# A recommendation kernel: the last relus, sums and scalings of two tiles in another order and split

### What does this kernel compute?

```python
def _L0_rec_ref(x, Ws, bs):            # x: [B, 16, 256]
    xk = x
    outs = []
    for i in range(3):
        z = jnp.einsum('bfe,bge->bfge', x, xk).reshape(B_, F_ * F_, E_)
        z = jnp.swapaxes(z, 1, 2)
        z = jnp.einsum('bcl,oc->bol', z, Ws[i]) + bs[i][None, :, None]
        z = jnp.sum(jax.nn.relu(z), axis=-1)
        outs.append(z)
        xk = jnp.broadcast_to(z[:, :, None], (B_, F_, E_))
    return jnp.concatenate(outs, axis=1)
...
h = jnp.concatenate([z, dense_ctx], axis=1)
h = jnp.maximum(h @ W_top1 + b_top1, 0.0)
h = jnp.maximum(h @ W_top2 + b_top2, 0.0)
y = h @ W_top3
```

### What does the change do?

The first half of tile 6's layer 2 is scaled in two pieces. Of its second half ScalarE takes the first sum (`SUMMED`), and VectorE begins at the second. In `finish` ScalarE's last relu of tile 6 stands between the two groups of tile 7's layer-2 sums, and tile 7's `copy_h` stands ahead of `copy_score` of tile 6. ScalarE scales five columns of layer 2 instead of four in the tiles before the late ones. In tile 1 GpSimd multiplies one feature less in the last step, and VectorE one more. TensorE's idle matmuls (`keep_busy`) behind `top2` of tile 6 go from 5 to 2, with 2 more behind `top3`. The remaining edits count the semaphores for this.

```diff
--- before.py
+++ after.py
@@ -54,7 +54,7 @@
 
 POOL_G_FIRST = [0] * STEPS
 POOL_G = [[0, 0, 1, 1, 1, 1, 2, 2], [0, 0, 1, 1, 1, 1, 2, 1]]
-POOL_G_SECOND = [0, 0, 1, 1, 1, 1, 1, 2]
+POOL_G_SECOND = [0, 0, 1, 1, 1, 1, 1, 1]
 POOL_G_LAST = [0, 1, 2, 3, 3, 3, 3, 3]
 
 GATHERED_AT = [[], [], [0], [1, 2], [3], [4], [5], [6]]
@@ -73,12 +73,13 @@
 
 
 SHARED = 6
+SUMMED = 1
 POOL_PIECE = F // 4
 
 SPLIT = 3
 
 
-DVE_Z = [14, 12]
+DVE_Z = [14, 11]
 
 
 def pool_features(t, parity):
@@ -227,17 +228,20 @@
         def scaled(t, layer, half, i):
 
 
-            if is_last(t):
-                return 4 * t - 1 + 2 * (layer - 1) + (2 if i >= F // 4 else 1)
+            if pooled(t, layer):
+                return 4 * t + 2 * (layer - 1) + (2 if i >= F // 4 else 1)
             return 4 * t + 2 * (layer - 1) + half + 1
 
         def sums_done(t, layer):
 
 
 
-            if is_last(t):
-                return 4 * t + layer - 1
-            return 4 * t + 2 * layer - (1 if pooled(t, layer) else 0)
+            return 4 * t + (layer if is_last(t) else 2 * layer)
+
+        def pieces_pooled(t, layer, i):
+
+
+            return F // 2 // POOL_PIECE * (2 * late_count(t) + layer - 2) + i // POOL_PIECE + 1
 
         def pooled(t, layer):
 
@@ -533,7 +537,9 @@
                     act.wait_ge(y_scaled, 2 * t + layer)
                 for i in range(first, end):
 
-                    if i == first or is_last(t) and half == 0 and i == F // 4:
+                    if half == 1 and pooled(t, layer):
+                        act.wait_ge(y_pooled, pieces_pooled(t, layer, i))
+                    elif i == first or pooled(t, layer) and i == F // 4:
                         act.wait_ge(y_ready, scaled(t, layer, half, i))
                     o = layer * F + half * (F // 2) + i
                     y_o = y_of(t, layer)[:, half, i, :, :].rearrange("p g f -> p (g f)")
@@ -642,16 +648,18 @@
                 sum_layer(t - 1, other, 2, 0, end=F // 4, whole=False)
                 copy_p(t)
                 sum_layer(t - 1, other, 2, 0, first=F // 4)
+                sum_layer(t - 1, other, 2, 1, end=SUMMED)
                 sum_layer(t, parity, 1, 0, end=F // 4, whole=False)
                 relu_hid2(t - 2)
                 copy_h(t - 1)
                 sum_layer(t, parity, 1, 0, first=F // 4)
                 relu_hid1(t - 1)
-                sum_layer(t, parity, 2, 0)
+                sum_layer(t, parity, 2, 0, end=F // 4, whole=False)
+                relu_hid2(t - 1)
+                sum_layer(t, parity, 2, 0, first=F // 4)
                 copy_score(t - 2)
-                relu_hid2(t - 1)
+                copy_h(t)
                 copy_score(t - 1)
-                copy_h(t)
                 relu_hid1(t)
                 relu_hid2(t)
                 copy_score(t)
@@ -739,7 +747,7 @@
                     if is_late(t):
 
                         dve.wait_ge(y_shared, 2 * late_count(t) + 1)
-                if is_last(t) and half == 0:
+                if pooled(t, layer) and half == 0:
                     pieces = [(0, F // 4), (F // 4, F // 4)]
                 else:
                     pieces = [(0, F // 2)]
@@ -764,8 +772,7 @@
                 for i in range(first, end):
                     if pooled(t, layer) and (i == first or i % POOL_PIECE == 0):
 
-                        dve.wait_ge(y_pooled, F // 2 // POOL_PIECE * (2 * late_count(t) + layer - 2)
-                                    + i // POOL_PIECE + 1)
+                        dve.wait_ge(y_pooled, pieces_pooled(t, layer, i))
                     o = layer * F + F // 2 + i
                     y_o = y_of(t, layer)[:, 1, i, :, :].rearrange("p g f -> p (g f)")
                     last = dve.scalar_tensor_tensor(out=y_o, in0=y_o, scalar=bias_all[:, o:o + 1],
@@ -807,7 +814,7 @@
                 scale_layer(t - 1, other, 1, 1)
                 share_layer(t - 1, other, 1)
                 scale_layer(t - 1, other, 2, 0)
-                share_layer(t - 1, other, 2, 0, POOL_PIECE)
+                share_layer(t - 1, other, 2, SUMMED, POOL_PIECE)
                 copy_z0_part(t)
                 share_layer(t - 1, other, 2, POOL_PIECE, POOL_PIECE + 2)
                 copy_z0(t, parity)
@@ -922,7 +929,7 @@
 
                 pe.wait_ge(pt_copied, t + 1)
 
-                need(pe, y_ready, 4 * t - 1 if is_last(t) else 4 * t)
+                need(pe, y_ready, 4 * t)
                 by_group = p_ps[:, :, :, :].rearrange("p l o (c i) -> p c (l o) i", i=4)
                 for i in range(4):
                     last = pe.transpose(by_group[:, :, :, i], pt[:, i * P:(i + 1) * P], ident[:, :])
@@ -1058,8 +1065,9 @@
                 top1(t - 1)
                 top3(t - 2)
                 top2(t - 1)
-                keep_busy(5)
+                keep_busy(2)
                 top3(t - 1)
+                keep_busy(2)
                 turn_h(t, parity, t)
                 top1(t)
                 top2(t)
```

### What does the profiler show before the change?

How to read it: one execution, slowest core, us unless ns; L and a number is a source line. 1 busy time by engine, 2 the same in 40 slices (tenths; PEclk the granted TensorE clock), 3 DMA queues, 4 the chain that set the end, 5 groups by cost and what they waited for, 6 DMA issues and landing times.

```text
span 301.8 us, 5742 instructions
## 1 busy us (share of the span) xinstructions
PE 238.8 (79%) x2127; PEld 111.3 (37%) x2127; DVE 279.2 (93%) x170; ACT 239.2 (79%) x728; POOL 249.1 (83%) x191
## 2 busy tenths in 40 slices
PE   0548987698877798787888798698997798899776
PEld 0422333332332235332463245322462145433664
DVE  0599999979999999999999999999899999999990
ACT  1323526249996989989999989988899989998994
POOL 6777789889888988889888898889889899994750
PEclk9999999889979999999999999997999999999999
DMA  3533331222132112322132112321222110000000
GB/s 87 168 105 106 104 91 37 73 75 66 35 90 70 55 37 70 90 57 68 54 89 70 45 45 73 88 55 53 72 72 71 55 51 2 2 2 2 1 2 1
DMA packets 9309, 18.02 MB, mean 60 GB/s; under 512 B 4553, under 2 KB 5121, under 8 KB 9282
## 3 DMA queue, kind: packets, MB, share of 16 engines
q0 software_dynamic: 6144, 16.79, 19.4%
q1 hardware_dynamic: 3138, 0.87, 1.4%
HBM read 17.64 MB, written 0.00 MB: 58 GB/s over the span
## 4 chain that ended last, share of the span: by engine, by line
ACT 30%; PE 25%; POOL 16%; DVE 13%; issue 12%; DMA 3%; DVEq 0%; ACTq 0%; POOLq 0%
PE acc L873 18%; ACT y L540 13%; POOL rows L355 12%; DVE prod L709 5%; DVE y L751 4%; POOL prod L370 4%; ACT xt L464 4%; DVE prod L712 3%; ACT relu L483 3%; ACT prod L540 3%; DMA rows<-in_tbl,idx 3%; PE x_ps L847 2%; ACT diag L473 2%; ACT y L527 2%; ACT hid L554 1%
## 5 line engine op out<-in xcount | busy, mean ns | idle before, releaser
L709 DVE TENSOR_TENSOR prod<-xt,x_ps 128x1024 f32<-128x1024 f32 (+11 forms) x48 | 157.3, 3324 | 1.9 <-ACT xt L464 1.9
L355 POOL DMA_INDIRECT rows<-in_tbl,idx x128 | 123.0, 961 | 33.9 <-issue 30.9
L873 PE MATMUL acc<-prod,w 128*32 128x512 f32 x896 | 112.5, 620 | 30.1 <-ACT relu L483 10.8
L540 ACT ACTIVATE y<-y,bias_all 128x256 f32<-128x256 f32 x210 | 103.7, 502 | 1.2 <-DVE y L751 1.2
L847 PE MATMUL x_ps<-ident,rows 128*128 128x128 f32 x256 | 43.3, 303 | 19.8 <-DMA rows<-in_tbl,idx 17.5
L873 PEld LDWEIGHTS acc<-prod,w 128*32 128x32 f32 x896 | 27.8, 111 | 83.1 <-issue 72.7
L464 ACT COPY xt<-x_ps 128x512 f32<-128x512 f32 x64 | 36.6, 584 | 27.3 <-PE x_ps L847 27.3
L751 DVE TENSOR_TENSOR y<-p_ps,h 128x1792 f32<-128x1792 f32 (+2 forms) x27 | 52.1, 1931 | 4.0 <-ACT y L540 2.2
L712 DVE TENSOR_TENSOR prod<-xt,x_ps 128x3072 f32<-128x3072 f32 (+3 forms) x16 | 54.5, 3446 | 0.0
L847 PEld LDWEIGHTS x_ps<-ident,rows 128*128 128x128 f32 x256 | 30.5, 153 | 46.6 <-issue 35.4
L483 ACT ACTIVATE relu<-acc,bias_bank 128x512 f32<-128x512 f32 (+1 forms) x40 | 26.0, 654 | 20.6 <-PE acc L873 20.6
(11 more groups left out here) (84 smaller groups left out, 170.8 us busy)
## 6 DMA issues: line engine op xcount, KB each, us to landing
rows<-in_tbl,idx POOLq DMA_INDIRECT x128, 2.8
w<-in_W_top SPq DMA_DIRECT2D x1, 512.0 KB
idx<-in_ids SPq DMA_DIRECT2D x8, 8.0 KB, 1.8
w<-in_W_top SPq DMA_DIRECT2D x1, 128.0 KB
h<-in_dense_ctx SPq DMA_DIRECT2D x8, 8.0 KB, 1.7
w_rows<-in_L_rec_Ws SPq DMA_DIRECT2D x1, 48.0 KB
bias_all<-in_L_rec_bs SPq DMA_DIRECT2D x1, 24.0 KB
vec_rows<-in_b_top SPq DMA_DIRECT2D x1, 2.0 KB
```

The source lines that it names most:

```text
L355: pool.indirect_dma_start(out=rows[:, f, :], out_offset=None, in_=tables[f], in_offset=bass.IndirectOffsetOnAxis(ap=idx[:, parity, f:f + 1 ...
L540: last = act.activation(y_o, y_o, ACT.Relu, bias=bias_all[:, o:o + 1], accum_out=h[:, parity, o:o + 1])
L709: dve.tensor_tensor(out_, a, b, ALU.mult).then_inc(dve_mult, 1)
L873: last = pe.matmul(acc[ACC_OF_BANK[k]][32 * c:32 * c + 32, 0:cols], weights[:, half, :], groups[c][:, :, half * P:(half + 1) * P], start=( ...
```

### How long did it take before?

| what | value |
|---|---|
| median of 3 runs | 302.5 us (302.03 to 302.8) |
| the profiled execution | 303.63 us, span 301.8 us |
| VectorE (DVE) busy | 279.2 us, 93% |
| GpSimd (POOL) busy | 249.1 us, 83% |
| ScalarE (ACT) busy | 239.2 us, 79% |
| TensorE (PE) busy | 238.8 us, 79% |
| granted clock, mean | 0.983 |

### What was expected?

The prediction took VectorE to bound the middle and a chain across four engines the tail: 302.5 - 1.05 (middle) - 0.75 (tail) = 300.7 us, range 299.8 to 302.0.

### What happened to the run time?

Change in run time: -0.42%.

| kernel | median | lowest to highest | ratio to before, 95% interval |
|---|---|---|---|
| before, 22 runs | 304.12 us | 302.01 to 305.1 | |
| changed, 22 runs | 302.37 us | 300.84 to 303.48 | 0.9958 (0.9938 to 0.9978) |

The changed kernel is faster by 0.42%, which is 1.3 us of 304.12 (0.7 to 1.9); the two medians are 1.75 us apart. The three runs of before that the forecast started from, 302.03 to 302.8, are among its nine lowest; the 22 runs lie in groups near 302.0, 302.7, 304.1 and 305.0. The profiled execution of the changed kernel took 301.17 us with a span of 299.4 us, against 301.8 us before.

The account below looks back on a forecast made before the run.

Parts of the forecast that it names:

- the tail's, 0.75 us: From 277 us: splitting tile 6's layer-2 scaling and moving its last relu amid the sums bring h's copy 0.75 us earlier.
- VectorE as the bound: Middle of the run: VectorE, busy 33.00 of 33.00 us in 135 to 168 us, sets the pace; ScalarE 31.92.
- tile 1 as a loss: Tile 1: VectorE takes over 512 elements from GpSimd and pays 0.55 us.
- A column is worth 0.13 us a half, 1.6 us in all.: Layer 2 of tiles 0 to 5: twelve halves, each 0.13 us shorter per column, save VectorE 1.6 us.
- The rival that the forecast priced at 303.5 us: Middle: ScalarE, with six more columns, becomes the bound and feeds VectorE late, about 303.5 us; chance of slower 0.09.
- the copy at 293.8: Tail: tile 7's h is copied at 293.8 instead of 295.58, 1.8 us earlier, 1.05 of which is the middle's.

Follow-up runs that it names:

- the tail alone: Changed kernel with both constants put back (ScalarE four columns of layer 2, GpSimd two features in tile 1's last step): 303.68 us, ratio 1.001.
- both constants of the middle with the old tail: Kernel before with two edits alone, five columns of layer 2 on ScalarE and one feature less for GpSimd in tile 1: 301.52 us, ratio 0.994.

### Why the forecast named the right direction and the wrong causes

The kernel before had a median of 302.5 us in three runs; the forecast was 300.7 us (299.8 to 302.0). Measured were 302.37 us against 304.12 us before, a ratio of 0.9958 (0.9938 to 0.9978). The medians are 1.75 us apart and the forecast's terms add up to 1.8, but that nearness is luck: one term had the wrong sign, and the tail's, 0.75 us, was not there in the runs. What put the time outside the range is the base; what failed in the mechanism is VectorE as the bound, and with it tile 1 as a loss. **The main cause of the gain is the one term that the forecast booked as a loss: GpSimd multiplies one feature less in tile 1.** That constant alone, in the kernel before, gave a ratio of 0.9931 (0.9898 to 0.9963). The five kernels measured with it ran at 0.9931 to 0.9971 with intervals clear of 1. The two measured without it, the changed kernel with this constant put back, at 0.9988 (0.9959 to 1.0018), and with the fifth column put back too, at 1.001 (0.9983 to 1.0037), cannot be told from the kernel before. The traces explain a part of the size: up to 115 us the constant brings VectorE forward by about 0.7 us, the lowest runs are 1.0 us apart, and the ratio stands for 2.1 us (1.1 to 3.1). In the pair of traces the rest is a wait of 1.19 us at 218 us of the kernel before, behind a fall of TensorE's granted clock; whether the constant makes such falls rarer stays open.

- **"VectorE bounds", read from a stretch in the middle (33.00 of 33.00 us busy).** It held there, not in tiles 1 and 2, where it matters, and not at 218 us. In the kernel before VectorE waited 0.45 us at 81 us, 0.58 at 115 and 1.19 at 218 us for ScalarE's sums. The second wait was set by GpSimd: its multiply ended just before TensorE's round at 91.50, TensorE's rounds released ScalarE's relu at 110.05, and the sums behind that released VectorE. With tile 1's constant alone these came at 90.22 and 108.76, and VectorE's scaling came at 114.77 instead of 115.67, without a wait.
- **"Tile 1 costs VectorE 0.55 us."** The instruction did grow by 0.53 us (6.61 to 7.14), but the sign of the step was wrong. The wait at 81 us took up most of it, and GpSimd, 1.11 us lighter there (a multiply of 1.30 instead of 2.41 us), brought forward what waited for it. The Trainium skill, "GPSIMD Engine Reference", section "Elementwise — side-by-side cycle accounting", has GpSimd at about half of VectorE's speed for an addition of two tensors of 2048 numbers (4497 against 2293 ns). This case's traces agree for products: GpSimd took 4.59 us for 2048 numbers and VectorE 2.28. So VectorE pays 0.53 us for the 1.11 us that GpSimd is spared.
- **"A column is worth 0.13 us a half, 1.6 us in all."** The half shrank by 0.14 us, but the saving was kept only where VectorE did not wait for ScalarE. With tile 1's constant in both kernels and the old tail, the one with the fifth column needed 143.23 us from 121 to 264 us and the one without it 144.42: 1.19 us kept. Elsewhere it became a wait. Without tile 1's constant VectorE waited 1.25 us for ScalarE at 115 us instead of 0.56, and started at 115.46 instead of 115.52. In the changed kernel waits of 0.16 and 0.27 us came up at 114 and 148 us that the kernel without the column does not have, and one of 1.60 us at 217 us, after the granted clock had fallen to 0.77 in 205 to 210 us. In runs the column made no difference that is clear of the noise: ratios of 0.9958 with it and 0.9959 without in the new tail, 0.994 and 0.9931 in the old. The rival that the forecast priced at 303.5 us, ScalarE as the one that feeds VectorE late, is thus half true: it ate a part of the gain and did not make the kernel slower.
- **"The tail brings 0.75 us."** At full clock it brought 0.48: from the start of tile 6's layer 2 to the copy of tile 7's h, 17.92 instead of 18.40 us. The forecast had the copy at 293.8; it came at 293.14, because the changed kernel was ahead by 1.96 us at the start of the tail and not by 1.05. Of these 1.96 us, 0.65 was there before the first instruction that the change alters, so what the middle brought in this pair of traces is 1.31. Behind the copy nothing changed (6.22 and 6.26 us to the end), as forecast. What the forecast left out is TensorE's clock. In three of the five profiled executions with the new tail (one of the five with the relu back in its old place) the granted clock was 0.50 (1.2 GHz) at 288 to 291 us; the stretch from tile 6's layer 2 to the copy then took 19.88 to 20.23 us. The relu that was moved amid the sums makes the sums depend on TensorE's second product, which ends at 289.98 at full clock, 0.16 us before the relu starts, and takes 3.78 instead of 2.05 us at the low clock. In the old order one fall was traced, and it lasted 3 to 4 us instead of over 6; it cost 0.57 us (18.96 against 18.39). In the runs, the tail alone gave 1.001 (0.9983 to 1.0037), and both constants of the middle with the old tail 0.994 (0.9914 to 0.9967), a median of 301.52 us: 0.85 below the full change, though the intervals overlap. So the new tail brought nothing in the runs, and may have cost something.
- **The base.** The sum started from 302.5 us, the median of three runs; over 22 runs the same kernel has 304.12, in groups up to 3 us apart. That alone puts the measured time 1.6 us above what the same gain from 302.5 would give, and out of the range. The range had been drawn for errors in the gain only.

The Trainium skill, "TensorE: Matmul & The Clock Gate", section "What's actually happening", says that a gate sets the array's clock to one of two levels by how busy TensorE has been of late. The traces agree on the levels (0.50 and 1.00 of 2.4 GHz). With nearly the same work ahead of it the clock fell in the execution with the tail alone and not in the changed kernel's: TensorE was busy 1.68 of 3 us in 285 to 288 us in the first and 1.69 in the second, and 13.61 and 13.10 of 15 us ahead of that.

Several things stay open. Whether the new tail makes the fall more frequent or longer is one: the clock fell in three of five profiled executions with it, for over 6 us each time, and in one of three with the old tail, for 3 to 4 us, too few to say. Whether more of the idle matmuls ahead would hold the clock up was not tried. With the tail alone the clock fell between 287 and 288 us, ahead of the place where their number was cut for tile 6 (292.28), so the cut there did not start it. With the relu put back behind the sums in the changed kernel, the highest run stayed at 303.48 us; where these runs come from is not settled either.

### What carries over to other kernels?

An engine that is busy 100% in the middle of a run is not shown to bound the first tiles. Follow its waits there back over two or three engines: work taken from it ahead of such a wait lengthens the wait, and work taken from the engine at the head of the chain brings forward all that waits for it. Compare two traces from the first instruction that the change alters, because a lead that is there already is not the change's. Before an instruction that waits for TensorE is put among others that the end depends on, see that its slack is larger than what that product loses at half the clock. And where executions of one kernel lie in groups up to 3 us apart, a base of three runs says little of the absolute time.

### What did the runs show of the hardware?

One kernel's executions lie in groups: the kernel before had runs near 302.0, 302.7, 304.1 and 305.0 us with mean granted clocks from 0.994 to 0.955, and the mean does not order them, as runs of 301.98 us at 0.966 and 304.97 us at 0.977 show.

The profiled executions, one each of eight kernels, show that it matters where the clock falls. Most falls held it at 0.50 for 3 to 4 us, those in three tails for over 6. In the three executions with a fall at 58 to 62 us VectorE waited 1.56 to 1.62 us for ScalarE at 65 us, in the other five 1.11 to 1.21. In the three with a fall between 203 and 209 us it waited 1.19 to 1.60 us at 217 us, in the other five not at all. In the two with a fall at 104 to 107 us it waited 1.59 us at 116 us, in the other six at most 1.25. Falls between 83 and 90 us, in seven of the eight, left no wait on VectorE's scalings up to 108 us. In the tail a fall of over 6 us cost about 2 us in the new order, and one of 3 to 4 us cost 0.57 in the old.
